# Second attention: value sums in three bf16 products, their lower parts made by GpSimd

**Profile.** One profiled execution on the slowest core, in us unless ns is written; L12 is line 12 of the kernel. 1 busy time (PEld: TensorE's weight loads), 2 busy tenths in 40 slices (PEclk: granted clock), 3 DMA queues, 4 the chain that ended last, 5 costly groups with the idle time before them and its releaser, 6 DMA issues.

```text
span 395.8 us, 9026 instructions
## 1 busy us (share of the span) xinstructions
PE 364.4 (92%) x3456; PEld 316.4 (80%) x3456; DVE 229.7 (58%) x769; ACT 164.9 (42%) x402; POOL 189.2 (48%) x103
## 2 busy tenths in 40 slices
PE   4999999999888999999998997899999689999985
PEld 3888888888678999999996695688888588889872
DVE  1742254344364455565556934677878677787676
ACT  1144444242415333344433136677772334434340
POOL 0011930202219399898985058002134517788843
PEclk9999999999898999999999599699999799999998
DMA  8999900000002878878813900000000157898523
GB/s 267 426 406 436 395 7 1 28 0 28 2 1 71 321 272 318 312 271 301 318 32 97 393 33 0 2 0 2 2 28 28 53 179 247 296 276 295 200 58 121
DMA packets 15875, 64.54 MB, mean 163 GB/s; under 512 B 2912, under 2 KB 8032, under 8 KB 11104
## 3 DMA queue, kind: packets, MB, share of 16 engines
q1 hardware_dynamic: 14304, 59.88, 41.4%
q0 software_dynamic: 1536, 4.20, 3.4%
HBM read 54.70 MB, written 9.37 MB: 162 GB/s over the span
## 4 chain that ended last, share of the span: by engine, by line
PE 76%; DVE 10%; ACT 5%; DMA 3%; POOL 3%; issue 2%; DVEq 0%; SPq 0%; POOLq 0%
PE ps L876 10%; PE ps L878 9%; PE ps L877 9%; PE ps L532 8%; PE ps L590 4%; PE ps L539 4%; PE ps L1321 4%; PE ps L567 4%; PE ps L1519 3%; PE ps L1333 3%; PE ps L1309 3%; PE ps L1186 2%; PE ps L551 2%; DMA wslot<-blob_dram 2%; POOL area_q L1083 2%
## 5 line engine op out<-in xcount | busy, mean ns | idle before, releaser
L876 PE MATMUL ps<-xeT,wslot 128*128 128x160 bf16 x384 | 83.7, 238 | 7.8 <-DVE xeT L946 4.9
L877 PE MATMUL ps<-xeT,wslot 128*128 128x160 bf16 x384 | 83.4, 238 | 0.0
L1083 POOL TENSOR_TENSOR area_q<-wslot 128x4096 bf16<-128x4096 f32 x8 | 56.1, 7013 | 25.1 <-DMA wslot<-blob_dram 25.0
L1089 POOL TENSOR_TENSOR area_w<-wslot 128x2048 bf16<-128x2048 f32 x16 | 57.6, 3601 | 5.3 <-DMA wslot<-blob_dram 5.2
L878 PE MATMUL ps<-xeT,area_q 128*128 128x160 bf16 x256 | 54.4, 236 | 0.0
L876 PE MATMUL ps<-hid,wslot 128*128 128x160 bf16 x256 | 53.7, 233 | 0.0
L877 PE MATMUL ps<-hid,wslot 128*128 128x160 bf16 x256 | 53.6, 233 | 0.0
L878 PE MATMUL ps<-hid,area_w 128*128 128x160 bf16 x256 | 53.5, 233 | 0.0
L876 PEld LDWEIGHTS ps<-xeT,wslot 128*128 128x128 bf16 x384 | 38.5, 100 | 12.2 <-DVE xeT L946 4.6
L964 DVE TENSOR_TENSOR ps<-act_g,ps 128x160 f32<-128x160 f32 x64 | 21.0, 329 | 38.5 <-ACT act_g L922 38.5
L1083 POOL TENSOR_TENSOR area_w<-wslot 128x2048 bf16<-128x2048 f32 x8 | 28.8, 3600 | 28.8 <-DVE xn L264 16.6
(11 more groups left out here) (193 smaller groups left out, 803.0 us busy)
## 6 DMA issues: line engine op xcount, KB each, us to landing
wslot<-blob_dram SPq DMA_DIRECT2D x24, 1024.0 KB, 6.4
wslot<-blob_dram SPq DMA_DIRECT2D x8, 2048.0 KB, 8.0
slots_dram<-hid SPq DMA_DIRECT2D x8, 544.0 KB, 11.0
xe<-slots_dram SPq DMA_DIRECT2D x14, 128.0 KB, 4.9
slots_dram<-ye SPq DMA_DIRECT2D x14, 128.0 KB, 5.0
area_x<-x_dram SPq DMA_DIRECT2D x4, 384.0 KB, 6.4
area_w<-wq_dram SPq DMA_DIRECT2D x1, 1024.0 KB, 9.4
area_w<-wk_dram SPq DMA_DIRECT2D x1, 1024.0 KB, 11.3
```

Source lines behind the costliest of these rows:

```text
L876: nc.tensor.matmul(out, w_high[:, s, high_at:high_at + P], x_high, start=first, stop=False)
L877: nc.tensor.matmul(out, w_high[:, s, high_at:high_at + P], x_low, start=False, stop=False)
L1083: nc.gpsimd.tensor_tensor(w_low1[L][:, s, :], wslot[:, s, 0:SECOND[L]], w_high[:, s, 0:SECOND[L]], ALU.subtract).then_inc(main[L].low1_rea ...
L1089: nc.gpsimd.tensor_tensor(w_low2[:, s, :], wslot[:, s, o:o + KF * D], w_high[:, s, o:o + KF * D], ALU.subtract).then_inc(main[L].low2_read ...
```

**Starting point.**

| what | before |
|---|---|
| median of 3 runs | 394.78 us |
| profiled execution's own time, and its span | 397.48 us, 395.8 us |
| TensorE matmul busy | 364.4 us (92%) |
| VectorE busy | 229.7 us (58%) |
| ScalarE busy | 164.9 us (42%) |
| GpSimd busy | 189.2 us (48%) |
| share of TensorE in the chain that ended last | 76% |
| L1333 ("sums") in it | 3% |
| L1321 ("kernel" products) in it | 4% |
| L1309 (angles) in it | 4% |

**Reference program.**

```python
Qf = _phi(Q, rf, m)
Kf = _phi(K, rf, m)
KV = jnp.einsum('bhnd,bhnv->bhdv', Kf, V)
QKV = jnp.einsum('bhnd,bhdv->bhnv', Qf, KV)
K_sum = jnp.sum(Kf, axis=2)
Z = jnp.maximum(jnp.einsum('bhnd,bhd->bhn', Qf, K_sum)[..., None], 1e-06)
out = (QKV / Z).transpose(0, 2, 1, 3).reshape(B, T, D)
return out @ wo.T
```

**Change tried.**

`am_low` and `vs_low` are bf16 tiles in an unused part of `area_a`. `am_high` and `vs_high` are views of the upper 16 bits of the float32 numbers of `am` and `vs1`, so every second bf16 in memory. A lower part is the float32 number less its upper part, rounded to bf16. GpSimd makes the lower part of `vs1` once, and that of `am` in each of the 16 steps, in its own program order between the norms and scatters of tiles 0 and 1. "sums" waits for the lower part and makes high x high, high x low and low x high, in place of one float32 product. The semaphores of the first loads (`x_ld`) are used again for the loads of rows of the experts.

```diff
+        am_low = area_a[:, o:o + 4 * P].bitcast(BF16).rearrange("p (b a n) -> p b a n", b=2, a=4)
+        o += 4 * P
+        vs_low = area_a[:, o:o + NT * H1 * (DH1 + 1) // 2].bitcast(BF16).rearrange("p (t h d) -> p t h d", t=NT, h=H1)
+        am_high = am.bitcast(BF16).rearrange("p b a (n t) -> p b a n t", t=2)[:, :, :, :, 1]
+        vs_high = vs1.bitcast(BF16).rearrange("p t h (d u) -> p t h d u", u=2)[:, :, :, :, 1]
...
                     if n == 0:
-                        pe.wait_ge(vs_ready, 1)
-                    pe.wait_ge(A_taken, n + 1)
+                        pe.wait_ge(vs_low_ready, 1)
+                    pe.wait_ge(am_low_ready, n + 1)
                     if t and g == 0:
                         pe.wait_ge(on1_ready, t)
                     for a in range(4):
                         hd = 4 * g + a
-                        mm = nc.tensor.matmul(ps[:, 5, hd * (DH1 + 1):(hd + 1) * (DH1 + 1)], am[:, n % 2, a, :],
-                                              vs1[:, t, hd, :], start=True, stop=True)
+                        to = ps[:, 5, hd * (DH1 + 1):(hd + 1) * (DH1 + 1)]
+                        nc.tensor.matmul(to, am_high[:, n % 2, a, :], vs_high[:, t, hd, :], start=True, stop=False)
+                        nc.tensor.matmul(to, am_high[:, n % 2, a, :], vs_low[:, t, hd, :], start=False, stop=False)
+                        mm = nc.tensor.matmul(to, am_low[:, n % 2, a, :], vs_high[:, t, hd, :], start=False, stop=True)
                     mm.then_inc(av_done, 1)
...
+        def kernel_low_pool(pool, n):
+            pool.wait_ge(A_taken, n + 1)
+            nc.gpsimd.tensor_tensor(am_low[:, n % 2, :, :], am[:, n % 2, :, :], am_high[:, n % 2, :, :],
+                                    ALU.subtract).then_inc(am_low_ready, 1)
+
+        def values_low_pool(pool):
+            pool.wait_ge(vs_ready, 1)
+            nc.gpsimd.tensor_tensor(vs_low, vs1, vs_high, ALU.subtract).then_inc(vs_low_ready, 1)
...
-            norm(0)
-            scatter(pool, 1, 0, xin)
-            norm(1)
-            scatter(pool, 1, 1, xin)
+
+            values_low_pool(pool)
+            for n in range(4 * NT):
+                kernel_low_pool(pool, n)
+                if n in (7, 11):
+                    norm((n - 7) // 4)
+                if n in (10, 14):
+                    scatter(pool, 1, (n - 10) // 4, xin)
             norm(2)
             norm(3)
             scatter(pool, 1, 2, xin)
```

More of the change, by code:

```diff
@@ L223, in build @@
         on1 = sb("on1", [P, D])
+        o = 2 * 4 * P + NT * D + 3 * 4 * P
+        am_low = area_a[:, o:o + 4 * P].bitcast(BF16).rearrange("p (b a n) -> p b a n", b=2, a=4)
[3 more added lines that the diff above has]
+        vs_high = vs1.bitcast(BF16).rearrange("p t h (d u) -> p t h d u", u=2)[:, :, :, :, 1]
         x_ld = [sem(f"x_ld{t}") for t in range(NT)]
@@ L718, in __init__ @@
                 self.layer, self.rows = layer, rows
-                self.x_load = [sem(f"{name}_x_load{s}") for s in range(slots)]
+                self.x_load = x_ld[2 * layer:2 * layer + 2] if more else [sem(f"{name}_x_load{s}") for s in range(slots)]
                 self.stored = [sem(f"{name}_stored{s}") for s in range(slots)]
@@ L983, in next_rows @@
             def next_rows(s, loaded):
-                pe.wait_ge(m.x_load[s], loaded)
+                pe.wait_ge(m.x_load[s], 16 + loaded)
                 rows_in_pe(pe, m, s)
@@ L1161, in build @@
              "F_taken", "feat_ready", "A_full", "A_taken", "av_done", "on1_ready", "oT_full", "oT_ready"))
-        whole_ready = sem("whole_ready")
+        whole_ready, am_low_ready, vs_low_ready = (sem(n) for n in ("whole_ready", "am_low_ready", "vs_low_ready"))
         def project1_pe(pe):
```

**Estimate beforehand.** TensorE was taken as the bound where the change acts; 4.5 us saved over 14 rounds less 1.8 us given back makes -2.7 us on 394.78 us, with a little shift kept: 392.2 us, 8 in 10 between 390.0 and 395.2.

**Outcome.** The changed kernel is slower. It took 399.66 us (median of 12 runs, 397.19 to 403.84); the kernel before, on the same chips, 397.1 us (12 runs, 393.53 to 408.14). The profiled execution took 400.19 us, with a span of 398.5 us.

The account below looks back on a forecast made before the run.

Parts of the forecast that it names:

- A step of sums costs 0.36 to 0.75 us in place of 0.99 us: In "sums", twelve bf16 products replace one float32 product; TensorE saves 0.25 to 0.6 us a round, say 0.5.
- The rounds get 4.5 us shorter, as VectorE and ScalarE allow: TensorE's 14 rounds shrink about 0.5 us early, 0.4 us late, before ScalarE or VectorE bound them: about 4.5 us.
- GpSimd is idle there and has more than a round's time: In most rounds, GpSimd's 0.9 us lower part of four blocks fits its idle time before "sums" wants it.
- The last lower part, behind the scatter, gives back 1.8 us: Step 15: lower part behind tile 1's scatter moves the end of sums from 302.10 to 303.9, losing 1.8 us.
- Both terms pass to the end unchanged: After step 15, divide, projection and last tile's routing follow one another, so -4.5 + 1.8 = -2.7 us reaches the end.
- The way to the other side: Strided products as dear as before, GpSimd's waits at scatters and end 1.8 and 0.7 us: 397.3 us; over 0.5% slower: 0.10.

**Why the prediction was wrong.**

Forecast were 392.2 us and "faster"; the kernel got 1.0% slower. **The main cause** is the work that GpSimd was given in the rounds: with TensorE's products unchanged but no lower parts of the blocks made, the kernel took 391.07 us (0.9867 of before) in place of 399.66 us (1.0098). It costs in two ways of about the same size, shown apart: from that 0.9867, lower parts in steps 0 to 14 alone gave 1.0016, in step 15 alone 0.9991. The forecast was 4.5 us saved in the rounds less 1.8 us at their end. In the traces the changed kernel's rounds are 2.3 us shorter than before, the stretch from the last mask to the last divide is 2.4 us longer, the one from there to the mixture 2.3 us and the last one, behind the mixture, 2.3 us.

- *A step of sums costs 0.36 to 0.75 us in place of 0.99 us.* Better than said: 0.32 us, twelve products 0.025 us apart, though two thirds of the weights are read with a stride of two. The Trainium skill, "TensorE: Matmul & The Clock Gate", section "Wait — 56ns, not 53.3ns?", says that start-to-start never drops below about 25 ns however few columns there are; the trace agrees.
- *The rounds get 4.5 us shorter, as VectorE and ScalarE allow.* The allowance was there: with no lower parts of the blocks the rounds, from the first time that VectorE masks a step's blocks (mask 0) to the last (mask 15), shrank from 51.48 to 45.15 us, 6.3 us, of which some 0.8 us is that TensorE's clock was at half for less of the first rounds (an estimate: one gap of 4.00 us before, 3.17 us in the next one at full clock). The forecast's own 0.5 and 0.4 us a round over 14 rounds would be 5.6 to 7 us; nothing in it says why it took 4.5. The changed kernel's rounds took 49.19 us, all of the gain in the first half; masks 7 to 15 took 28.35 us, before 28.22 us.
- *GpSimd is idle there and has more than a round's time.* This is the step that failed. GpSimd was in time for "sums" in the rounds (with float32 products and no wait for lower parts, but GpSimd still making them, masks 9 to 15 took 20.85 us, as the changed kernel's 20.82), but the prediction asked only when GpSimd would be done, and put what its instruction does to VectorE at nothing. Three kinds of VectorE instruction that started during a lower part (1.04 to 1.12 us each) ended 0.02 to 0.18 us behind it: a one-hot of 160 numbers took 1.08 us in place of 0.38, a cast of two numbers 0.56 in place of 0.17, a tensor_scalar of 16 numbers 0.69 in place of 0.17. Together 2.7 us, on VectorE, which had become what the late rounds hang on; masks 7 to 15 took 25.76 us without lower parts, 28.35 us with them. The Trainium skill, "SBUF — State Buffer", section "Who interferes with whom", tells that VectorE and GpSimd share a pair of ports, that a VectorE instruction with two inputs in SBUF contends with a GpSimd instruction that reads SBUF, that a cast or tensor_scalar in a two-port mode contends too, and that the one that issues later then fully blocks. The trace agrees for these three, and also in that roundings, which have one input in PSUM, kept their 0.68 us. Not every tensor_scalar was held: those of one number a partition kept their 0.15 us.
- *The last lower part, behind the scatter, gives back 1.8 us.* Right in kind: last mask to divide grew from 1.99 to 4.38 us, 2.4 us. The lower part took 1.06 us, not 0.9. With the scatter put behind it, mask to divide took 2.36 us, and the kernel 396.54 us.
- *Both terms pass to the end unchanged.* Missed: the clock. TensorE was idle for 4.03 us and then worked at half clock; from the divide to the mixture took 13.93 us in place of 11.64. With four products that nobody reads put into the wait, the clock stayed at full, the stretch took 11.80 us and the kernel 395.22 us, 0.9982 of before. But the wait isn't the only thing that lets the clock fall. With no wait the stretch took 12.78 us (no lower parts of the blocks) and 13.43 us (lower parts in all steps but the last), so between these traces the wait itself adds 0.5 us of the 2.3. The rest comes without it, in kernels where TensorE is less busy than before; no run sets that cause apart.
- *The way to the other side* was foreseen as dear strided products together with GpSimd's waits. The products were cheap; the kernel ended there by GpSimd's work and by the clock.

What stays open: the last 2.3 us of the changed kernel's trace. Its closing products ran at half clock (11.77 us, before 9.49), and so they did with the lower part of step 15 alone (11.81), but not in the four kernels with no wait, a shorter wait or a filled one (9.19 to 9.21). In the eighth trace, of float32 products with GpSimd's work kept, they were at half clock in part (11.00 us) though there was no such wait. Of the changed kernel's runs the two fastest (397.19 and 397.41 us) had the highest mean clock of all, 0.955, and seven of 399.06 to 400.39 us had 0.944. That the wait at 296 us sets the clock at 388 us is not shown.

**What to carry to other kernels.**

An engine's idle time is free only if its instruction doesn't hold up a neighbour that has become the bound: before giving GpSimd elementwise work, list the VectorE instructions beside it that have two SBUF inputs or are casts or tensor_scalars of more than one number a partition, and count each that can fall on it as delayed by up to the whole GpSimd instruction. Put what the path waits for ahead of what nobody waits for in a queue's order: one swap was worth 0.65%, at the edge of what the intervals tell apart. And where a change lets TensorE rest, cost the stretch behind the rest at half clock as well: here 11.80 us at full clock became up to 13.93 us.

**What the runs showed of the hardware.**

- A hold-up goes as far as the GpSimd instruction is long. In the kernel with the last lower part moved, this timeline shows VectorE scaling values while GpSimd makes the last lower part of the next mixture's weights: 0.42 us became 3.72 us. Three of the eight traces have it. In all eight the tensor_scalar just ahead, of 128x128 numbers, took 1.13 to 1.86 us and ended 0.08 us behind a GpSimd instruction, so a hold-up was there in the kernel before too.

```profile
240.18 3.60 POOL L1096 TENSOR_TENSOR area_w<-wslot 128x2048 bf16<-128x2048 f32 x1
240.34 3.72 DVE L1233 TENSOR_TENSOR area_q<-area_a,qks 128x256 f32<-128x256 f32 x1
...
244.06 0.41 DVE L1233 TENSOR_TENSOR area_q<-area_a,qks 128x256 f32<-128x256 f32 x1
```

- Small instructions are held too, but not the smallest tensor_scalars. In this timeline of the changed kernel a cast of two numbers that starts during a lower part takes 0.56 us in place of 0.17, while two tensor_scalars of one number, during another, take the 0.15 us that they always take.

```profile
275.53 1.04 POOL L1373 TENSOR_TENSOR area_a<-area_q 128x512 bf16<-128x512 f32 x1 [1.87 <-DVE area_q L1416]
...
276.04 0.56 DVE L393 CAST i2f<-i 128x2 f32<-128x2 uint32 x1
...
283.50 1.05 POOL L1373 TENSOR_TENSOR area_a<-area_q 128x512 bf16<-128x512 f32 x1
283.62 0.15 DVE L263 TENSOR_SCALAR var<-mv 128x1 f32<-128x1 f32 x1
283.81 0.15 DVE L266 TENSOR_SCALAR rstd<-var 128x1 int32<-128x1 int32 x1
```

- 3.7 us of unneeded float32 products on TensorE made the kernel 1.16% faster than leaving it idle in the same wait.
- A narrow bf16 product with its weight load costs 0.025 us, a float32 one of the same shape 0.248 us (0.99 us for four): ten times as much. So with 17 moving columns three bf16 parts beat one float32 product by three to one on TensorE (0.32 us in place of 0.99 us for a step).
